# Projecting the 257th keys and values of all sixteen groups once a layer, in a two-layer perceiver kernel on one Trainium2 core

## The chip, the core and the metric

The kernel runs on one core of one Trainium2 chip. The metric is the device time of one execution in microseconds (us). Five engines work side by side, each with its own queue: TensorE (PE; its weight loads are shown apart as PEld), VectorE (DVE), ScalarE (ACT), GpSimd (POOL), and SyncE (SP), which issues most of the transfers. Semaphores order them. TensorE writes into eight PSUM banks, which DVE or ACT empty.

## What is computed

64 batch items go through two layers. Each layer is a cross-attention of 32 queries to 257 context rows (16 heads of 8), a self-attention over the 32 queries, and a mixture of 8 experts of which each token takes 2. All is float32. The part that the change touches is this one:

```python
x            (64, 32, 128)
ctx_1024     (64, 257, 128)          # the same context in both layers
mask         (64, 1, 32, 257)        # layer 0 only
K = ctx @ Wk.T + bk ; V = ctx @ Wv.T + bv      # per layer, 257 rows an item
P = softmax(Q K^T / sqrt(8)  [masked in layer 0])
x = x + (P V) @ Wo.T + bo
```

257 is 256 + 1: the last key and the last value of each item do not fit the tiles of 128, and the kernel treats them apart, as a "tail".

## The kernel before

The 64 items are 16 groups of 4 (`NG`, `GB`). A **job** is one group in one layer: jobs 0 to 15 are layer 0, jobs 16 to 31 layer 1. Three jobs are in flight (`STREAMS`); job n uses the buffers n % 3, and job n - 3 is its predecessor in them. Each job is a chain of **steps** that pass from engine to engine:

- `kproj` (2 matmuls of 128x512, ACT empties into `KT`), `vproj` (8 of 128x128, ACT empties into `V`): keys and values of the first 256 rows from `ctxT`, which a transfer brought.
- `kvtail`: two matmuls with the 4 last context rows of the group (columns 1024 to 1027 of `ctxT`); DVE adds the bias and writes the four keys into column 256 of `KT`, then copies the four values to `vt`.
- `ln`, `lnT`, `qproj`, `bq`: the queries. `lnT` is a DVE instruction (`xn`), a transpose on PE and a copy on ACT.
- `scores` (4 a job, each four matmuls of 32 rows, side by side in four row groups, into four banks), `soft` (16 a job: DVE takes the maximum, ACT the exponential), `ptrans`, `pv`.
- `tailV`: the weights of key 257, scaled on ACT by `vt` and added by DVE.
- `sel`, `rT`, `norm`, `oproj`: normalize, project out. Then the self-attention (`qk`, `kself`, `vself`, in layer 0 also `lines`, `linesN`, `linesU`, `linesT`, `jlines`; `sscore`, `snorm`, `sptrans`, `spv`, a second `norm` and `oproj`), and `route`, the choice of experts.

The experts work on parts of 8, 8, 8 and 5 groups, with rows sorted by expert through DRAM (`scat`, `gath` on POOL; tiles `tT`, `tup`, `tdown`), and for the last three groups as dense tiles, each expert on all rows.

The order of all steps on each engine is made ahead of the run. A list scheduler (`list_schedule`) walks through the steps with a duration for each (`step_parts`), what each needs (`all_tasks`), and a priority from tables of numbers (`STICK`, `EAGER`, `BONUS`, `WHEN` and others). Its result is five fixed queues and the bank of each step. On the chip each engine goes through its queue in that order and waits on semaphores; a step that is not ready holds up all behind it on its engine.

Lines that the text comes back to: L842 loads `ctxT`, and waited for `kvtail_done`, `v_done` and `kT_done` of the predecessor; L1096 and L1097 are the two matmuls of `kvtail`, L1399 and L1401 its two DVE instructions; L1115 is `scores`, L1426 and L1430 the DVE part of `soft`; L1416 is the `xn` of `lnT`; L995 is `linesN` on POOL, a power of 16 columns; L1018 and L1021 are `norm` on POOL, on which the `oproj` at L1158 waits; L1039 is `scat`; L1504 is `gap` of `route`.

Of the kernel before, what the change touches and what calls it, by code (L numbers as in the profile page):

```python
# [30 lines left out]
GB = 4  # L31
# [89 lines left out]
def step_parts(kind, n, m):  # L121
# [4 lines left out]
        "kvtail": ((PE, .365), (DVE, .25)), "ln": ((DVE, .54), (POOL, .79)), "xpb": ((POOL, .43),),  # L126
# [27 lines left out]
FIRST = {("kproj", PE): (5.8, 9.5, 13.0), ("ln", DVE): (5.8, 9.5, 13.0), ("xpb", POOL): (5.8, 9.5, 13.0),  # L154
# [10 lines left out]
def all_tasks():  # L165
# [19 lines left out]
    def attention(n):  # L185
# [5 lines left out]
        if again:  # L191
            add("ctx", n, 0, ("kproj", p, 1, VACT), ("vproj", p, 1, VACT), ("kvtail", p, 0, DVE))
# [9 lines left out]
        add("kvtail", n, 0, ("kproj", n, 1, PE))  # L202
# [5 lines left out]
        for b in range(GB):  # L208
            add("scores", n, b, *([] if b else [("bq", n, 0, POOL), ("kproj", n, 1, VACT), ("kvtail", n, 0, DVE)]))
            for u in range(NGR * b, NGR * b + NGR):  # L210
                add("soft", n, u, ("scores", n, b, PE), *([] if u or l else [("mask", n, 0, DVE)]))
# [5 lines left out]
        add("tailV", n, 0, ("soft", n, U - 1, VACT), act=[("kvtail", n, 0, DVE), ("bo", 0, 0, DVE)],  # L217
# [252 lines left out]
def build_order():  # L470
# [17 lines left out]
    for x in by_start:  # L488
        if takes[x]:
# [77 lines left out]
def perceiver(nc, x_d, ctx_d, mask_d, wsq_d, blob0_d, blob1_d, const_d, bcol_d, brow_d, rows_d, made_d, out_d):  # L567
# [10 lines left out]
    with ExitStack() as ctx:  # L578
# [1133 lines left out]
```

## Time and profile before

| | |
|---|---|
| median of 3 runs | 963.7 us (961.56 to 964.31) |
| the profiled execution | 964.35 us, its span 962.5 us |
| busy share: PE, PEld, DVE, ACT, POOL | 90%, 73%, 72%, 73%, 65% |
| granted TensorE clock, mean | 0.977 of full speed |
| transfers | 108.99 MB, 113 GB/s on the mean |

The span goes from the first to the last instruction of the profiled execution; 1.85 us of its time lie around it. A matmul of float32 shows as two records. "Busy" of a group is the union of its records, and matmuls overlap each other, so that the busy times of two lines that follow each other can't be added to a time on the clock; the distance from start to start can. "Idle before ... <-" names what ended an engine's idle time.

### The profile page before, as it was taken

How to read it: one execution, taken by the hardware profiler on the slowest of the kernel's cores; microseconds unless marked ns; L12 is line 12 of the kernel's file. 1: busy time of each engine (PE TensorE's matmuls, PEld its weight loads, DVE VectorE, ACT ScalarE, POOL GpSimd, SP SyncE). 2: the span in 40 equal slices, each digit the busy share in tenths (PEclk: the TensorE clock that was granted, in tenths of full speed). 3: DMA queues.
4: the chain of work that ended last, by engine and by line, in shares of the span. 5: the costliest groups of instructions: out<-in, count | busy, mean ns of one | idle time of the engine just before them, and what ended most of it. 6: DMA issues, size and time to landing. Idle time of an engine off the chain costs nothing.

```text
span 962.5 us, 28826 instructions
## 1 busy us (share of the span) xinstructions
PE 865.0 (90%) x9934; PEld 699.2 (73%) x9934; DVE 692.8 (72%) x2269; ACT 705.6 (73%) x2309; POOL 625.7 (65%) x835
## 2 busy tenths in 40 slices
PE   6996989988986999988898999998889999999997
PEld 4675766666764788866666888776666888887897
DVE  3776767776866878787686687797775866665685
ACT  4995788887985956887878767888889785764522
POOL 5587687887798965688658722586578444662540
PEclk9998898998998999999999999999999999999999
DMA  9821110111141267221014176121041355777786
GB/s 254 238 59 31 45 46 23 47 46 45 45 144 35 80 190 202 62 58 45 9 36 145 44 211 180 37 73 54 23 167 34 115 148 174 245 205 235 230 266 202
DMA packets 69485, 108.99 MB, mean 113 GB/s; under 512 B 8608, under 2 KB 48928, under 8 KB 69216
## 3 DMA queue, kind: packets, MB, share of 16 engines
q1 hardware_dynamic: 65632, 99.55, 34.7%
q0 software_dynamic: 3712, 7.61, 2.7%
q8 instruction: 83, 1.36, 0.6%
q14 instruction: 58, 0.48, 0.2%
HBM read 93.63 MB, written 13.50 MB: 111 GB/s over the span
## 4 chain that ended last, share of the span: by engine, by line
PE 49%; ACT 15%; DVE 14%; POOL 12%; issue 7%; DMA 2%; SPq 1%; DVEq 0%; POOLq 0%; ACTq 0%
PE bank L1247 7%; PE bank L1255 7%; PE bank L1122 5%; ACT P L1290 4%; PE bank L1197 4%; PE bank L1115 4%; PE bank L1135 4%; PE bank L1089 3%; ACT PT L1301 3%; ACT P L1293 3%; POOL rows L1039 2%; PE bank L1082 2%; PE bank L1214 2%; POOL lnn L995 2%; ACT P L1322 1%
## 5 line engine op out<-in xcount | busy, mean ns | idle before, releaser
L1122 PE MATMUL bank<-cst,P 128*128 128x128 f32 x1024 | 155.0, 281 | 12.2 <-ACT P L1290 5.5
L1301 ACT COPY PT<-bank 128x512 f32<-128x512 f32 x256 | 155.4, 614 | 13.0 <-PE bank L1122 10.0
L1293 ACT ACTIVATE P<-bank,nmax 128x257 f32<-128x257 f32 x256 | 128.1, 509 | 29.9 <-DVE nmax L1430 29.5
L1290 ACT ACTIVATE P<-P,nmax 128x257 f32<-128x257 f32 x256 | 134.2, 528 | 19.9 <-DVE nmax L1426 19.9
L1122 PEld LDWEIGHTS bank<-cst,P 128*128 128x128 f32 x1024 | 115.0, 144 | 46.0 <-issue 25.2
L1426 DVE CUSTOM_DVE_ANT_0 P<-bank,maskb,mscale 128x257 f32<-128x257 f32 x256 | 111.2, 476 | 11.4 <-PE bank L1115 11.1
L1115 PE MATMUL bank<-KT,spread 32*128 32x257 f32 x1024 | 92.4, 433 | 20.2 <-issue 6.4
L1430 DVE TENSOR_REDUCE nmax<-bank 128x1 f32<-128x257 f32 x256 | 95.9, 413 | 14.1 <-PE bank L1115 13.8
L1255 PE MATMUL bank<-blob,hT 128*128 128x128 f32 x696 | 96.4, 280 | 6.3 <-DVE hT L1588 4.4
L1255 PEld LDWEIGHTS bank<-blob,hT 128*128 128x128 f32 x696 | 85.2, 191 | 14.8 <-issue 9.6
L1247 PE MATMUL bank<-xgT,blob 128*128 128x128 f32 x688 | 91.4, 278 | 4.3 <-issue 2.3
L1247 PEld LDWEIGHTS bank<-xgT,blob 128*128 128x128 f32 x688 | 82.9, 192 | 8.3 <-issue 4.0
L968 POOL TENSOR_TENSOR spread<-qs,cst 128x512 f32<-128x512 f32 x64 | 66.6, 1041 | 33.7 <-ACT qs L1314 17.7
L1018 POOL TENSOR_TENSOR On<-On 128x256 f32<-128x256 f32 x64 | 46.7, 730 | 58.7 <-DVE On L1462 58.0
L1049 POOL DMA_INDIRECT yb<-made,row x58 | 57.4, 990 | 34.5 <-DVE xall L1618 14.3
L1082 PE MATMUL bank<-ctxT,wsq 128*128 128x512 f32 x128 | 67.2, 621 | 7.6 <-DMA ctxT<-ctx_in 7.2
L1115 PEld LDWEIGHTS bank<-KT,spread 32*128 32x128 f32 x1024 | 42.8, 187 | 42.9 <-issue 29.0
L1135 PE MATMUL bank<-PT,V 128*32 128x128 f32 x2048 | 69.8, 278 | 1.6 <-ACT PT L1301 1.6
L1039 POOL DMA_INDIRECT rows<-xnall,row x58 | 59.6, 1027 | 16.1 <-issue 13.4
L1089 PE MATMUL bank<-wsq,ctxT 128*128 128x128 f32 x512 | 68.9, 281 | 0.4 <-ACT xgT L1356 0.2
L1367 ACT ACTIVATE hT<-bank,blob 128x128 f32<-128x128 f32 x128 | 36.7, 376 | 41.0 <-PE bank L1247 39.9
L1089 PEld LDWEIGHTS bank<-wsq,ctxT 128*128 128x128 f32 x512 | 62.3, 194 | 3.6 <-issue 2.0
(153 smaller groups left out, 2187.3 us busy)
## 6 DMA issues: line engine op xcount, KB each, us to landing
blob<-blob_in SPq DMA_DIRECT2D x64, 578.0 KB, 4.3
blob<-blob_in SPq DMA_DIRECT2D x46, 384.0 KB, 3.6
ctxT<-ctx_in SPq DMA_DIRECT2D x32, 514.0 KB, 3.8
maskb<-mask_in SPq DMA_DIRECT2D x64, 128.5 KB, 2.8
xg<-rows SPq DMA_DIRECT2D x86, 64.0 KB, 3.0
made<-yt SPq DMA_DIRECT2D x86, 64.0 KB, 2.8
rows<-xg SPq DMA_DIRECT2D x2, 1472.0 KB, 13.2
wsq<-wsq_in SPq DMA_DIRECT2D x1, 1032.0 KB, 6.1
```

The source lines that it names most:

```text
L1082: nc.tensor.matmul(ps[:, :], w(f"k{l}"), ctxT[s][:, m * 512:m * 512 + 512], start=True, stop=True).then_inc(full, 1)
L1089: ins = nc.tensor.matmul(ps[:, k * 128:k * 128 + 128], ctxT[s][:, a:a + 128], w(f"v{l}"), start=True, stop=True)
L1115: nc.tensor.matmul(bank[bank_of[step, g]][:, 0:SK], BQ[s][rows, m, :, :], KT[s][rows, m, :], start=True, stop=True, tile_position=(32 * g, ...
L1122: ins = nc.tensor.transpose(ps[:, k * 128:k * 128 + 128], P[s][:, 2 * m + k // 2, (k % 2) * 128:(k % 2) * 128 + 128], ident)
L1135: ins = nc.tensor.matmul(ps[32 * g:32 * g + 32, 128 * b:128 * b + 128], V[s][:, 2 * b + k, 32 * g:32 * g + 32], PT[:, place_of[n, b][0], ( ...
L1247: ins = nc.tensor.matmul(ps[:, k * 128:k * 128 + 128], blob[q % NW][:, k * 128:k * 128 + 128], tokens, start=True, stop=True)
L1255: ins = nc.tensor.matmul(ps[:, 0:128], hT[:, q % NH, k * 128:k * 128 + 128], blob[q % NW][:, 512 + 128 * k:640 + 128 * k], start=(k == 0), ...
L1290: nc.scalar.activation(P[s][:, m, :], P[s][:, m, :], ACT.Exp, bias=nmax[s][:, m:m + 1], scale=-1.0, accum_out=sums[s][:, m:m + 1]).then_in ...
L1293: nc.scalar.activation(P[s][:, m, :], ps[:, 0:SK], ACT.Exp, bias=nmax[s][:, m:m + 1], accum_out=sums[s][:, m:m + 1]).then_inc(exp_done[s], 1)
L1301: nc.scalar.copy(PT[:, where, m % 2 * 512:m % 2 * 512 + 512], ps[:, :]).then_inc(pt_done[s], 1)
L1426: nc.vector.tensor_tensor_reduce(P[s][:, m, :], ps[:, 0:SK], mbias[s][:, b, :], mscale[s][:, b:b + 1], LOWEST, ALU.add, ALU.min, nmax[s][: ...
L1430: nc.vector.tensor_reduce(nmax[s][:, m:m + 1], ps[:, 0:SK], X, ALU.max, negate=True).then_inc(max_done[s], 1)
```

## The change

The 64 last context rows (16 groups of 4) become 64 columns `ctail` of the weight tensor `wsq`, and come with its first load, which grows from 384 to 448 columns. `ctxT` shrinks from 1028 to 1024 columns. `kvtail` is now one step a layer: two matmuls of 64 columns, and two DVE instructions of 64 columns into `ktail` and `vtail`, kept for the layer. It no longer waits for a `ctxT`. Layer 0's is the first step of PE's queue; layer 1's stands among the steps of job 8. Each job gets a new step `ktail` on DVE: a copy of its four keys, SBUF to SBUF, into column 256 of its `KT`. It may overwrite that column only when the predecessor's last `scores` have been computed, so it waits for the last bank of that step. `tailV` reads `vtail`. The load of `ctxT` no longer waits for a `kvtail`.

Three small work tiles of the sort now share one buffer (`early`). All tables of the scheduler have new numbers, so the five queues are ordered anew all over.

```diff
-        "kvtail": ((PE, .365), (DVE, .25)), "ln": ((DVE, .54), (POOL, .79)), "xpb": ((POOL, .43),),
+        "kvtail": ((PE, .36), (DVE, .4)), "ktail": ((DVE, .15),), "ln": ((DVE, .54), (POOL, .79)), "xpb": ((POOL, .43),),
...
-            add("ctx", n, 0, ("kproj", p, 1, VACT), ("vproj", p, 1, VACT), ("kvtail", p, 0, DVE))
+            add("ctx", n, 0, ("kproj", p, 1, VACT), ("vproj", p, 1, VACT))
...
-        add("kvtail", n, 0, ("kproj", n, 1, PE))
+        if n == NUMBER[l, 0]:
+            add("kvtail", n, 0, *([("scores", NUMBER[0, NG // 2], 0, PE)] if l else []))
+        add("ktail", n, 0, ("kvtail", NUMBER[l, 0], 0, DVE), *([("scores", p, GB - 1, PE)] if again else []))
...
-STICK = 0.3053
-EAGER, REACH, LAG = 0.00477, 0.0066, -9.24
+STICK = 2.3765
+EAGER, REACH, LAG = 678.77954, 0.0085, -0.8
...
-WFIRST = 3 * 128
+WFIRST = 3 * 128 + NG * GB
...
-        ctxT = each("ctxT", [128, GB * KM + GB])
+        ctxT = each("ctxT", [128, GB * KM])
...
-        vt = each("vt", [128, 2, GB])
+        ktail = [sb(f"ktail{l}", [128, NG, GB]) for l in range(2)]
+        vtail = [sb(f"vtail{l}", [128, NG, GB]) for l in range(2)]
...
-                wait(sp, kvtail_done[s], i * 2)
                 wait(sp, v_done[s], i * 2)
                 wait(sp, kT_done[s], i * 2)
...
-                    pe.wait_ge(ctx_in[s], i * 16 + 16)
-                    t = GB * KM
-                    nc.tensor.matmul(ps[:, 0:4], w(f"k{l}"), ctxT[s][:, t:t + GB], start=True, stop=True)
-                    nc.tensor.matmul(ps[:, 4:8], w(f"v{l}"), ctxT[s][:, t:t + GB], start=True,
+                    half = NG * GB
+                    nc.tensor.matmul(ps[:, 0:half], w(f"k{l}"), w("ctail"), start=True, stop=True)
+                    nc.tensor.matmul(ps[:, half:2 * half], w(f"v{l}"), w("ctail"), start=True,
                                      stop=True).then_inc(full, 1)
...
-                        pe.wait_ge(kvtail_done[s], at(i, 2, 2))
+                        pe.wait_ge(ktail_done[s], at(i, 1, 1))
...
+                elif kind == "ktail":
+                    dve.wait_ge(kvtail_done, 2 * l + 1)
+                    if i:
+                        wait_full(dve, ("scores", n - STREAMS, GB - 1), NGR - 1)
+                    nc.vector.tensor_copy(KT[s][:, :, KM], ktail[l][:, g, :]).then_inc(ktail_done[s], 1)
```

Three places show how the queues changed. In these rows a buffer's number says whose stream it is (`KT1`: jobs 1, 4, 7 and so on), except for the banks.

**PE, start of the program.** Before:

```order
L1082 MATMUL bank0<-ctxT0,wsq 128x512
L1082 MATMUL bank1<-ctxT0,wsq 128x512
L1096 MATMUL bank2<-ctxT0,wsq 128x4
L1097 MATMUL bank2<-ctxT0,wsq 128x4
L1101 MATMUL bank3<-cst,xn0 128x128
L1089 MATMUL bank4<-wsq,ctxT0 128x128 x4
```

And of the changed kernel:

```order
L1099 MATMUL bank0<-wsq 128x64
L1100 MATMUL bank0<-wsq 128x64
L1086 MATMUL bank1<-ctxT0,wsq 128x512
L1086 MATMUL bank2<-ctxT0,wsq 128x512
L1104 MATMUL bank3<-cst,xn0 128x128
L1093 MATMUL bank4<-wsq,ctxT0 128x128 x4
```

The tail step went from behind `kproj` to the front, ahead of anything that needs `ctxT`. Of the 32 such pairs of matmuls in the queue before, two stand in this one.

**DVE, around the `route` of job 8, whose first instructions are MAX and `gap`.** Before:

```order
L1480 TENSOR_TENSOR P0<-bank2,cst 128x512
L1489 TENSOR_REDUCE nmax0<-P0 128x16
L1502 MAX top82<-bank5 128x8
L1504 TENSOR_TENSOR gap<-top82 128x1
L1506 MAX_INDEX at82<-top82,bank5 128x8
L1508 TENSOR_TENSOR chosen1<-at82,cst 128x16
L1513 TENSOR_TENSOR either1<-chosen1 128x8
L1518 TENSOR_TENSOR counted1<-counted1,either1 128x8
L1467 TENSOR_TENSOR xall<-bank3,xpb1 128x128
L1416 TENSOR_SCALAR xn2<-xall,mv2,rstd2 128x128
```

And of the changed kernel, first a few rows ahead of that `route`, where the COPY of `KT1` is the new step of job 13 and the ISA rows are `soft` of job 10:

```order
L1419 BN_STATS st62<-xall 128x6
L1421 BN_AGGR mv2<-st62 128x2
L1411 COPY KT1<-ktail0 128x4
L1436 ISA P1,nmax1<-bank4,maskb1,mscale1 128x257
L1436 ISA nmax1 128x1
L1426 TENSOR_SCALAR xn0<-xall,mv0,rstd0 128x128
```

and then the `route` itself:

```order
L1436 ISA P1,nmax1<-bank6,maskb1,mscale1 128x257
L1436 ISA nmax1 128x1
L1426 TENSOR_SCALAR xn2<-xall,mv2,rstd2 128x128
L1512 MAX top82<-bank6 128x8
L1514 TENSOR_TENSOR gap<-top82 128x1
L1516 MAX_INDEX at82<-top82,bank6 128x8
```

`xn2`, the first `lnT` of job 11, stood behind the whole `route` of job 8 and an `oproj`; it now stands ahead of them. The copy for job 13 stands just ahead of the last four `soft` of its predecessor, job 10. So do 26 of the 29 copies for jobs 3 to 31; the other three stand one or two `soft` earlier or one later.

**POOL, around the first `linesN` of job 1.** Before:

```order
L990 TENSOR_TENSOR P1<-P1 128x96
L968 TENSOR_TENSOR spread1<-qs1,cst 128x512
L995 TENSOR_TENSOR lnn1<-lss1,cst 128x16
L1018 TENSOR_TENSOR On0<-On0 128x256
L1021 TENSOR_TENSOR On0<-On0 128x128
L1018 TENSOR_TENSOR On2<-On2 128x256
L1021 TENSOR_TENSOR On2<-On2 128x128
```

And of the changed kernel:

```order
L994 TENSOR_TENSOR P1<-P1 128x96
L1022 TENSOR_TENSOR On0<-On0 128x256
L1025 TENSOR_TENSOR On0<-On0 128x128
L999 TENSOR_TENSOR lnn1<-lss1,cst 128x16
L1022 TENSOR_TENSOR On2<-On2 128x256
L1025 TENSOR_TENSOR On2<-On2 128x128
L1003 TENSOR_TENSOR lp1<-P1,lrn1 128x16x6
```

The `norm` of job 0 (`On0`) stood behind the power of job 1 and now stands ahead of it; `spread1`, which stood ahead of both, comes later.

## Rows read from the trace of the kernel before

**Rows 1.** The page's head: busy time and share of the span.

```profile
PE 865.0 (90%) x9934; PEld 699.2 (73%) x9934; DVE 692.8 (72%) x2269; ACT 705.6 (73%) x2309; POOL 625.7 (65%) x835
```

**Rows 2.** Stretches: length, busy (records) of PE, PEld, DVE, ACT, POOL; clock; DMA.

```profile
0.00:545.00 545.00, 476.40 (x5450) 368.55 (x5454) 388.79 (x1300) 424.27 (x1357) 413.37 (x535) 0.96 0.30 84
545.00:962.50 417.50, 388.61 (x4496) 330.62 (x4484) 304.01 (x969) 281.31 (x954) 212.32 (x301) 1.00 0.49 151
```

**Rows 3.** The page's chain that ended last, by engine.

```profile
PE 49%; ACT 15%; DVE 14%; POOL 12%; issue 7%; DMA 2%; SPq 1%; DVEq 0%; POOLq 0%; ACTq 0%
```

**Rows 4.** That chain in order of time: the first and last `kvtail` of 12.

```profile
19.92 0.18 PE bank L1096 x2
20.10 0.22 PE bank L1097 x2
...
781.68 0.39 PE bank L1096 x2
782.06 0.22 PE bank L1097 x2
```

**Rows 5.** PE's timeline at 18 to 21 us: start, length, instruction.

```profile
18.61 0.72 PE L1115 MATMUL bank<-KT,spread 32*128 32x257 f32 x8
19.76 0.35 PE L1096 MATMUL bank<-ctxT,wsq 128*128 128x4 f32 x2
19.96 0.36 PE L1097 MATMUL bank<-ctxT,wsq 128*128 128x4 f32 x2
20.19 1.02 PE L1089 MATMUL bank<-wsq,ctxT 128*128 128x128 f32 x7
```

**Rows 6.** PE's timeline at 72 us: matmuls of 128 columns.

```profile
72.02 0.38 PE L1162 MATMUL bank<-xnT,wsq 128*128 128x128 f32 x2
72.24 0.39 PE L1163 MATMUL bank<-xnT,wsq 128*128 128x128 f32 x2
```

**Rows 7.** DVE's groups: `kvtail`, and small operations on SBUF (busy, mean ns; idle before).

```profile
L1399 DVE TENSOR_SCALAR KT<-bank,bcol 128x4 f32<-128x4 f32 x32 | 7.0, 217 | 8.5 <-PE bank L1097 8.1
L1401 DVE COPY vt<-bank 128x4 f32<-128x4 f32 x32 | 4.8, 151 | 0.0
L1504 DVE TENSOR_TENSOR gap<-top 128x1 f32<-128x1 f32 x32 | 16.0, 499 | 1.1
L1518 DVE TENSOR_TENSOR counted<-counted,either 128x8 f32<-128x8 f32 x29 | 7.1, 245 | 1.3
```

**Rows 8.** `gap` alone: ns min/median/max.

```profile
L1504 DVE TENSOR_TENSOR gap<-top x32: 159/198/1479, 89.5 to 941.4; 128x1 f32<-128x1 f32 x32
```

**Rows 9.** Timeline of all engines at 293 to 297 us.

```profile
293.25 1.05 POOL L1039 DMA_INDIRECT rows<-xnall,row  x1 [0.20 <-issue]
293.94 1.48 DVE L1504 TENSOR_TENSOR gap<-top 128x1 f32<-128x1 f32 x1
294.33 1.06 POOL L1012 TENSOR_TENSOR P<-P,nmax 128x512 f32<-128x512 f32 x1
296.88 0.45 PE L1101 MATMUL bank<-cst,xn 128*128 128x128 f32 x1 [4.01 <-DVE xn L1416]
```

**Rows 10.** Timeline of all engines at 75 to 80 us.

```profile
75.35 2.91 POOL L995 TENSOR_TENSOR lnn<-lss,cst 128x16 f32<-128x16 f32 x1
79.64 0.46 PE L1158 MATMUL bank<-wsq,On 128*128 128x128 f32 x2 [3.27 <-POOL On L1021]
```

**Rows 11.** Stretches around these two waits, columns as in rows 2.

```profile
76.40:80.90 4.50, 0.50 (x3) 0.37 (x3) 3.27 (x8) 0.18 (x1) 4.34 (x6) 1.00 0.42 117
80.90:87.80 6.90, 5.58 (x24) 4.75 (x25) 3.06 (x9) 1.58 (x6) 4.07 (x10) 0.51 0.00 1
296.90:300.20 3.30, 2.03 (x7) 1.46 (x8) 2.16 (x5) 0.90 (x3) 2.79 (x4) 0.50 0.06 20
```

**Rows 12.** PE's first work, in the timeline.

```profile
5.65 3.75 PE L1082 MATMUL bank<-ctxT,wsq 128*128 128x512 f32 x4 [5.65 <-DMA ctxT<-ctx_in]
```

**Rows 13.** The view of transfers: the first load of `wsq` (KB, us to landing).

```profile
wsq<-wsq_in SPq DMA_DIRECT2D x1, 192.0 KB, 2.7
```

More of the change, by code:

```diff
@@ L153 @@
 FILLS = tuple(FREED) + ("scores", "rT", "qk", "tup")
-FIRST = {("kproj", PE): (5.8, 9.5, 13.0), ("ln", DVE): (5.8, 9.5, 13.0), ("xpb", POOL): (5.8, 9.5, 13.0),
+FIRST = {("kvtail", PE): (5.8,), ("kproj", PE): (5.8, 9.5, 13.0), ("ln", DVE): (5.8, 9.5, 13.0), ("xpb", POOL): (5.8, 9.5, 13.0),
          ("mask", POOL): (9.5, 13.0, 20.0), ("bo", PE): (18.0,)}
@@ L208, in attention @@
         for b in range(GB):
-            add("scores", n, b, *([] if b else [("bq", n, 0, POOL), ("kproj", n, 1, VACT), ("kvtail", n, 0, DVE)]))
+            add("scores", n, b, *([] if b else [("bq", n, 0, POOL), ("kproj", n, 1, VACT), ("ktail", n, 0, DVE)]))
             for u in range(NGR * b, NGR * b + NGR):
@@ L216, in attention @@
                 add("pv", n, b // 2, ("ptrans", n, 2 * b + 1, VACT), *([] if b > 1 else [("vproj", n, 1, VACT)]))
-        add("tailV", n, 0, ("soft", n, U - 1, VACT), act=[("kvtail", n, 0, DVE), ("bo", 0, 0, DVE)],
+        add("tailV", n, 0, ("soft", n, U - 1, VACT), act=[("bo", 0, 0, DVE)],
             dve=[("pv", n, PAIRS - 1, PE)])
@@ L554 @@
+WHEN = [7594.33, -1717.93, -6146.2, 1444.84, -5598.01, -1799.57, -7277.52, 174.92, 2531.28, 3362.54, 4673.78, 1063.0,
+        643.28, -18.11, 964.06, -3652.08, 3006.62, -1649.2, 5722.17, -1439.05, 1200.55, -1209.66, -2597.86, -5741.81,
+        -3787.33, -5521.1, -2494.2, 1045.17, 9782.75, -5487.19, -11343.74, 8322.78]
+WHEN_PART = [1075.03, -1523.13, -2458.06, -14316.07, -8614.36, -2518.43, -9272.63]
+LAG_TILE = [52.24, 252.52, 0.87, -330.61, -159.64, 15.71, -69.27]
 WCOL = {}
 _at = 0
-for _n, _w in (("k0", 128), ("v0", 128), ("q0", 128), ("q1", 128), ("k1", 128), ("v1", 128), ("o0", 128), ("o1", 128),
+for _n, _w in (("k0", 128), ("v0", 128), ("q0", 128), ("ctail", NG * GB), ("q1", 128), ("k1", 128), ("v1", 128), ("o0", 128), ("o1", 128),
@@ L694, in perceiver @@
         gates = sb("gates", [128, NP - NS, E_N])
-        over = sb("over", [128, E_N, GMAX])
+        early = sb("early", [128, E_N * GMAX * 3])
+        over = early[:, 0:E_N * GMAX].rearrange("p (e g) -> p e g", e=E_N)
         held = sb("held", [128, E_N])
@@ L1309, in _ @@
                             On[s][:, :, b, :], ps[:, 128 * b:128 * b + 128].rearrange("p (j s) -> p j s", j=J),
-                            ACT.Copy, scale=vt[s][:, i % 2, b:b + 1])
+                            ACT.Copy, scale=vtail[l][:, g, b:b + 1])
                     ins.then_inc(tail_done[s], 1)
```

123 lines of the change are left out of this document (60 added, 63 removed).

## The prediction

> **What bounds the kernel now.** I read the head of the page first. PE is busy for 865.0 us of 962.5, the other engines for 65 to 73% [rows 1], so PE stands still for 97.5 us in all and is the first suspect. The stretches divide that: up to 545 us PE is busy for 476.40 of 545.00 us (87%) beside an ACT at 78%, a POOL at 76% and a DVE at 71%, and the granted clock is 0.96; after 545 us it is busy for 388.61 of 417.50 (93%) with the clock at 1.00 [rows 2]. A mean of 0.96 from the two levels 2.4 and 1.2 GHz is about 8% of 545 us at the lower one, some 44 us, which gives PE 22 us less work. Then the chain that ended last: 49% of it is PE, 15% ACT, 14% DVE, 12% POOL [rows 3]. So PE bounds the second part nearly alone. In the first part the jobs pass from engine to engine and several of them end the waits in turn.
>
> **What is removed on PE.** A `kvtail` goes from 19.76 us to the start of the next matmul at 20.19 us [rows 5], 0.43 us. It stands 32 times in the queue, and 30 of them go. The two that are left have 64 columns. The trace has no matmul of that width; one of 128 columns takes 0.22 us from start to start (72.02 to 72.24) [rows 6], and one of 4 columns about as much (19.96 to 20.19) [rows 5], so the new pair costs 0.44 us from either side. Layer 0's goes first in the queue and needs only `wsq`, while PE stands until 5.65 us for `ctxT` [rows 12]: hidden. Saved on PE: 32 x 0.43 - 0.44 = 13.3 us, or 10.4 us with the 0.34 us that most of them have on the chain [rows 4].
>
> How much of this reaches the end? The least is what stood on the chain: 12 of the 32 steps, from 0.40 us for the first to 0.61 us for the last and 0.34 us for each of the ten between [rows 4], 4.4 us. The most is 13.3 us. By the trace 22 of the steps run before 545 us and 10 after. I take the ten whole (4.3 us), since PE has 93% there, and the 22 by half (4.7 us), since elsewhere the engine that PE waits for must be sooner too. **Term: -9.0 us (-4.4 to -13.3).**
>
> A rule of the Trainium skill speaks against this: its page "Perfetto Trace Analysis", section "Identifying the Most-Contended Engine", says that the busy time of matmuls is a bad measure of how full TensorE is, and that the weight loads' busy share should be taken. By it PE has 73%, the same as ACT and DVE, and only the chain's 4.4 us would be gained. The weighing is in the rival below.
>
> **DVE.** The two instructions of `kvtail` go: 7.0 + 4.8 = 11.8 us busy, and 8.1 us in which DVE waited for their matmuls [rows 7]. Added are four instructions of 64 columns, about 1 us, and 32 copies of four elements from SBUF to SBUF. No row has such a copy. The least is the same copy from PSUM, 0.151 us; the most is the mean of `gap`, 0.499 us for one element on SBUF [rows 7], whose median is 0.198 and whose longest is 1.479 us [rows 8]. `counted`, eight elements on SBUF, has 0.245 us [rows 7]. I take 0.30, near `counted` and with a little of `gap`'s stretch: 9.6 us. So -11.8 + 1.0 + 9.6 = -1.2 us of DVE, between -6.0 and +5.2. DVE holds 14% of the chain [rows 3], so -0.8 to +0.7 us at the end; I take 0.
>
> The copy also adds a wait. It stands ahead of the predecessor's `soft` 12 and waits for the fourth bank of `scores`, where that `soft` waits for the first. Behind it in the queue are four `soft`, behind these the `ptrans` on PE. But the four groups run side by side: all eight records of one `scores` take 0.72 us [rows 5], while eight of 257 columns one after the other would take about 8 x 0.22 = 1.8 us, from 0.11 us a record of 128 columns [rows 6]. So the fourth bank is full within some hundredths of the first, and the wait is nearly the one that `soft` has anyway: 0, at most 29 x 0.1 x 0.14 = 0.4 us.
>
> **Start and transfers.** The first load of `wsq` grows by 32 KB. At 2.7 us for 192 KB [rows 13] this makes `ctxT`, issued behind it, later by at most 0.45 us; most of that time is not volume, so I take +0.2 us. Later `ctxT` loads lose a wait, but they still wait for `v_done`, and PE waits for none of them. No cost and no gain.
>
> **The new order.** This is the unknown. Two of its moves meet the two longest waits that PE has behind its start. At 75.35 us POOL computes a power for 2.91 us; the `norm` of job 0 stands behind it, and PE waits 3.27 us for its `oproj` [rows 10]. PE is busy for 0.50 us of that stretch of 4.50, and after it the granted clock is 0.51 for 6.90 us [rows 11]: the level of 1.2 GHz, which costs half the stretch, 3.4 us. In the new queue that `norm` stands ahead of the power. At 293.94 us `gap` takes 1.48 us, lying beside two POOL operations that end at 294.30 and 295.39 us, and the `xn` of job 11 stands behind it: PE waits 4.01 us [rows 9], and the clock then is 0.50 for at least 3.30 us [rows 11], 1.6 us lost. In the new queue `xn` stands ahead of `gap`. Together at most 3.27 + 4.01 + 3.4 + 1.6 = 12.3 us; at the other end nothing, or a loss, where other steps come late instead. I take a third, -4 us, since ACT and POOL stand at 76 to 78% in this part and are next in line.
>
> **Sum.** 964.35 (the profiled execution: span 962.5 and 1.85 around it) - 9.0 + 0 + 0.2 - 4.0 = 951.5 us. That execution lies 0.65 us above the median of 963.7, so I predict 951 us.
>
> **Rivals.**
>
> *Only the chain counts.* PE's records overlap and it is less full than it looks; the other engines set the pace in all but the second part. For it: the first 545 us, where three engines have over 70% [rows 2]. Against: after 545 us the others have 73, 67 and 51%, and PE's idle time there is only 28.9 us. Time: 964.35 - 4.4 - 0.65 = 959 us. Chance 0.20. This is what the rule on weight loads in "Perfetto Trace Analysis" would give.
>
> *The whole gain.* 13.3 us on PE and the 12.3 us of the two waits: 964.35 - 25.6 - 0.65 = 938 us. Each long wait before 545 us was followed by a low clock, so fewer of them pay twice. Against: 12.3 us supposes that nothing takes their place. Chance 0.10.
>
> *The new order opens as many waits as it closes.* Each of the two cost 5 to 7 us with its low clock; two new ones take the 13 us back. Nothing in the profile of before speaks against it; the queue's moves are too many to follow. Time 964 us (961 to 967). Chance 0.14, a quarter of it beyond the upper bound of no change.
>
> *The copy blocks DVE: slower.* The old DVE pair read PSUM and never took long (means of 217 and 151 ns); `gap`, on SBUF, was held for 1.48 us beside POOL [rows 7, 9]. The copy reads and writes SBUF, and POOL is busy for 65% of the span. If each of the 29 copies waits for one POOL operation of 1.06 us [rows 9], just ahead of four `soft`, and all of that reaches PE, it costs 29 x 1.06 - 29 x 0.37 = +20 us, and the time is 964.35 + 20 - 9 - 0.65 = 975 us. It decides from about (9 + 4 + 2.9) / 29 = 0.55 us a copy on the path, over the 0.37 us of the removed pair. Against: `gap`'s median of 0.198 us [rows 8], and DVE's 28% of idle time, which takes up most. Chance 0.08. The Trainium skill has the mechanism: "SBUF — State Buffer", section "SBUF: two separate sides", says that VectorE and GpSimd share a pair of ports under an exclusive lock, so that a float32 copy from SBUF to SBUF waits for the whole GpSimd instruction. By that rule, `gap`'s row agrees.
>
> That the change does not take the work away can be left out: the queue shows two pairs of matmuls for 32.
>
> **How the numbers follow.** The likeliest case has 0.48, with its own range of 944 to 957 us. 0.3% (2.9 us) is about what a measurement of this kernel can tell from no change: 960.8 to 966.6 us. Faster: 0.48 + 0.20 + 0.10 = 0.78. Same: 0.10. Slower: 0.04 + 0.08 = 0.12. The range of 941 to 963 us holds the likeliest case, the chain's, and the nearer parts of the whole gain and of no change, about 0.8.
>
> **What would show it.** PE has 120 records less (30 pairs of two matmuls, two records each), and its busy time falls by up to 17 us, as the records of a pair cover 0.56 us (19.76 to 20.32) [rows 5]. PE's idle time stays at 90 to 98 us; if it grows by over 10 us, the new order is at fault. The waits of 3.27 and 4.01 us are gone, and the half-clock time before 545 us is under 44 us. The copy's mean is 0.2 to 0.4 us; a mean over 0.5 with `soft` late behind it would prove the last rival. If the time is near 959 us with PE's idle time grown by some 8 us spread over many short waits, the chain's rival holds. The prediction is wrong if the two waits come back elsewhere, or if ACT or POOL take over as what PE waits for.

## The result: slower by 1%

The changed kernel takes 974.85 us (median of 4 runs, 972.35 to 981.76) where the kernel before takes 963.47 us beside it (4 runs). The ratio is 1.0106, with a 95% interval of 1.0067 to 1.0144. The prediction of 951 us, range 941 to 963, was wrong in its sign. The profiled execution took 972.35 us, its span is 970.6 us, and the mean granted clock 0.974.

The page's head after, to be read beside [rows 1]:

```profile
PE 861.4 (89%) x9814; PEld 688.2 (71%) x9814; DVE 691.6 (71%) x2241; ACT 709.4 (73%) x2309; POOL 625.5 (64%) x835
```

The stretches after, columns as in [rows 2]:

```profile
0.00:545.00 545.00, 468.07 (x5324) 355.15 (x5325) 379.81 (x1281) 421.29 (x1344) 409.62 (x532) 0.96 0.28 83
545.00:970.60 425.60, 393.30 (x4492) 333.06 (x4490) 311.79 (x961) 288.09 (x967) 215.88 (x305) 1.00 0.49 150
```

And the chain after, as [rows 3]:

```profile
PE 44%; DVE 18%; ACT 17%; POOL 10%; issue 7%; DMA 2%; SPq 1%; DVEq 0%; POOLq 0%; ACTq 0%
```

PE has 120 records less, as the diff says, and 3.6 us less busy time. But its idle time went from 97.5 to 970.6 - 861.4 = 109.2 us. The chain says the same in another way: PE's share fell from 49 to 44%, and DVE and ACT took it.

The parts of the change that the prediction priced at nothing can be read next. DVE's groups after, as [rows 7]: the copy of four keys and `gap`.

```profile
L1514 DVE TENSOR_TENSOR gap<-top 128x1 f32<-128x1 f32 x32 | 11.1, 346 | 1.1
...
L1411 DVE COPY KT<-ktail 128x4 f32<-128x4 f32 x32 | 8.2, 262 | 10.3 <-PE bank L1118 10.2
```

The copy alone, ns min/median/max, as [rows 8]:

```profile
L1411 DVE COPY KT<-ktail x32: 151/173/1132, 7.4 to 785.9; 128x4 f32<-128x4 f32 x32
```

PE's first work after, as [rows 12]: start, length, and in brackets the wait before it.

```profile
4.12 0.69 PE L1099 MATMUL bank<-wsq 128*128 128x64 f32 x2 [4.12 <-DMA wsq<-wsq_in]
4.60 0.64 PE L1100 MATMUL bank<-wsq 128*128 128x64 f32 x2
5.57 3.78 PE L1086 MATMUL bank<-ctxT,wsq 128*128 128x512 f32 x4 [0.34 <-DMA ctxT<-ctx_in]
```

The copy's mean is 0.262 us. The new pair of layer 0 takes 0.48 us from start to start (4.12 to 4.60) and not 0.22, but it runs while `ctxT` is on its way, and the first `kproj` starts at 5.57 us for 5.65. The two long waits of [rows 9, 10] are gone or short, in PE's timeline after:

```profile
79.74 0.46 PE L1161 MATMUL bank<-wsq,On 128*128 128x128 f32 x2 [1.23 <-POOL On L1025]
...
330.43 0.30 PE L1104 MATMUL bank<-cst,xn 128*128 128x128 f32 x1 [2.83 <-DVE xn L1426]
```

The second row is the longest wait for an `xn` that is left, so nothing here looks like a loss. It stands in the middle of a stretch where one is plain. That stretch before:

```profile
300.00:345.00 45.00, 41.49 (x494) 31.90 (x492) 35.56 (x130) 38.27 (x130) 39.83 (x51) 0.97 0.26 70
```

and after:

```profile
300.00:345.00 45.00, 35.90 (x387) 26.07 (x388) 29.33 (x101) 30.51 (x96) 39.09 (x49) 0.89 0.12 36
```

PE, DVE and ACT all lose 5.6 to 7.8 us of work there and the clock falls to 0.89. The last `scat` of the first expert part comes at 345.6 us after and came at 325.6 before, so the tiles of that part cannot fill PE. This was the first suspect.

### The profile page after: what moved, and what is told of

Same layout as the page of the kernel before. It is cut to its first block, busy times and chain, and to the rows that moved or that the text cites. A ratio compares the mean times of both kernels' runs of the same rounds, so it can differ in the third digit from the quotient of the medians.

```text
span 970.6 us, 28555 instructions
## 1 busy us (share of the span) xinstructions
PE 861.4 (89%) x9814; PEld 688.2 (71%) x9814; DVE 691.6 (71%) x2241; ACT 709.4 (73%) x2309; POOL 625.5 (64%) x835
## 4 chain that ended last, share of the span: by engine, by line
PE 44%; DVE 18%; ACT 17%; POOL 10%; issue 7%; DMA 2%; SPq 1%; DVEq 0%; POOLq 0%; ACTq 0%
PE bank L1250 8%; PE bank L1258 7%; PE bank L1125 4%; PE bank L1200 4%; ACT P L1293 4%; PE bank L1118 3%; ACT PT L1304 3%; PE bank L1138 3%; ACT P L1296 3%; POOL rows L1043 2%; PE bank L1217 2%; POOL lnn L999 2%; DVE P L1436 2%; PE bank L1093 2%; ACT P L1325 2%
## 5 line engine op out<-in xcount | busy, mean ns | idle before, releaser
L1304 ACT COPY PT<-bank 128x512 f32<-128x512 f32 x256 | 152.8, 606 | 17.6 <-PE bank L1125 16.0
L1125 PEld LDWEIGHTS bank<-cst,P 128*128 128x128 f32 x1024 | 117.6, 145 | 49.4 <-issue 28.1
L1296 ACT ACTIVATE P<-bank,nmax 128x257 f32<-128x257 f32 x256 | 125.2, 501 | 29.9 <-DVE nmax L1440 29.3
L1258 PEld LDWEIGHTS bank<-blob,hT 128*128 128x128 f32 x696 | 85.0, 191 | 12.8 <-issue 9.1
L1250 PEld LDWEIGHTS bank<-xgT,blob 128*128 128x128 f32 x688 | 82.9, 192 | 10.2 <-issue 5.5
```

The lines of the kernel that those rows point to most:

```text
L1125: ins = nc.tensor.transpose(ps[:, k * 128:k * 128 + 128], P[s][:, 2 * m + k // 2, (k % 2) * 128:(k % 2) * 128 + 128], ident)
L1250: ins = nc.tensor.matmul(ps[:, k * 128:k * 128 + 128], blob[q % NW][:, k * 128:k * 128 + 128], tokens, start=True, stop=True)
L1258: ins = nc.tensor.matmul(ps[:, 0:128], hT[:, q % NH, k * 128:k * 128 + 128], blob[q % NW][:, 512 + 128 * k:640 + 128 * k], start=(k == 0), ...
L1296: nc.scalar.activation(P[s][:, m, :], ps[:, 0:SK], ACT.Exp, bias=nmax[s][:, m:m + 1], accum_out=sums[s][:, m:m + 1]).then_inc(exp_done[s], 1)
L1304: nc.scalar.copy(PT[:, where, m % 2 * 512:m % 2 * 512 + 512], ps[:, :]).then_inc(pt_done[s], 1)
```

## Experiments

"Before" was run again beside each set: 965.18, 966.64, 964.4 and 965.16 us in the four jobs. All ratios are to it.

### Which part of the change costs: four kernels

**e1: the projection with its copies, in the old order.** The changed kernel, with the queues and banks of before; only 30 `kvtail` steps are gone and each job has its copy where its `kvtail` stood on DVE. Against the changed kernel nothing but the queues and the banks differs.

```diff
-        orders, bank_of, place_of = build_order()
+    gone = {("kvtail", n, 0) for n in range(NJ) if n not in (0, NG)}
+    orders[PE] = [t for t in orders[PE] if t not in gone]
...
+        mine.append(("ktail", t[1], 0))
...
+    orders[DVE] = mine
```

> The tail projected once a layer, but in the five queues of the kernel before: its 30 other kvtail pairs are taken out of PE's queue, and in DVE's queue the copy of four keys stands where the two kvtail instructions stood. If the new order of the queues is what costs (theory 'order'), this is faster than before by the 4 to 13 us that I had taken for the removed pairs: 950 to 959 us. If the copy on DVE is what costs (theory 'copy'), it costs here too: 966 us or more. If PE's time in the pairs is worth nothing, 961 to 966 us.

Measured: 965.61 us, ratio 1.0001 (0.9978 to 1.0024). The work is taken away and the time stays. Its stretches:

```profile
0.00:545.00 545.00, 468.63 (x5340) 357.83 (x5341) 390.27 (x1279) 421.75 (x1350) 410.72 (x531) 0.96 0.29 84
545.00:962.00 417.00, 387.78 (x4475) 327.99 (x4473) 302.71 (x963) 284.71 (x960) 215.34 (x305) 1.00 0.49 151
```

PE is busy 8.6 us less in all (856.4 for 865.0) and the span is 961.8 for 962.5 us: PE's idle time took over nearly the whole of it.

That zero is a net of two things, since e1 has the copies too. In this order they are held longer than in the changed kernel: 12.8 us in all, mean 0.400 us, longest 3.11 us. The longest, with what POOL does meanwhile:

```profile
321.46 1.05 POOL L987 TENSOR_TENSOR spread<-qs,cst 128x512 f32<-128x512 f32 x1
321.98 3.11 DVE L1426 COPY KT<-ktail 128x4 f32<-128x4 f32 x1
322.45 0.61 POOL L1050 COPY tails<-P 128x512 f32<-128x512 f32 x1
323.03 1.03 POOL L994 TENSOR_TENSOR spread<-rsum,cst 128x512 f32<-128x512 f32 x1
324.03 1.04 POOL L1044 TENSOR_TENSOR P<-P,rsum 128x512 f32<-128x512 f32 x1
```

Before, DVE's two instructions in that place:

```profile
320.69 0.13 DVE L1399 TENSOR_SCALAR KT<-bank,bcol 128x4 f32<-128x4 f32 x1
320.73 0.15 DVE L1401 COPY vt<-bank 128x4 f32<-128x4 f32 x1
```

The copy ends at 325.09 us, just behind the last of four POOL operations that follow each other without a break (325.07). It is on e1's chain:

```profile
322.07 3.03 DVE KT L1426
```

All copies together hold 3.25 us of that chain. The `gap` just ahead of this one comes 1.2 us later than before (318.87 for 317.67), the first `tup` of the first expert part 2.7 us later (336.7 for 334.0), and by the last part this is made up (842.5 for 842.7). The repeat c1, below, has the same copy at 3.107 us. So from e1 alone the removed pairs could still be worth 3 us or so, with the copies taking it back; e1 without the copies was not run. What decides it is r1, below.

**e2: the changed kernel without the copies** of jobs 3 to 31 (column 256 of `KT` keeps the keys of jobs 0 to 2; that part of the result is left out).

```diff
-                        pe.wait_ge(ktail_done[s], at(i, 1, 1))
+                        pe.wait_ge(ktail_done[s], 1)
...
                 elif kind == "ktail":
+                    if i:
+                        continue
```

> The changed kernel without the copies of jobs 3 to 31 and without their wait; column 256 of KT keeps the keys of the first three jobs, so key 257 is left out of the computation for the others. 'Order': no change that can be told from the changed kernel, 971 to 977 us. 'Copy': most of the loss goes, 965 us or less.

Measured: 976.1 us, 1.0096 (1.0063 to 1.0129), as slow as the whole change. In this order the copy and its wait of 10.2 us cost nothing that can be told; the difference from the changed kernel is uncertain by some 5 us.

**e3: the pairs put back.** In the changed kernel the second `kproj` of each job first does two matmuls of four columns into its bank.

```diff
+                    if m == 1:
+                        nc.tensor.matmul(ps[:, 0:4], w(f"k{l}"), ctxT[s][:, 0:4], start=True, stop=True)
+                        nc.tensor.matmul(ps[:, 4:8], w(f"v{l}"), ctxT[s][:, 0:4], start=True, stop=True)
```

> The changed kernel with two matmuls of 4 columns put ahead of the second kproj of each job, into the same bank, which kproj then overwrites: PE's work of the removed pairs is back, 32 x 0.43 = 13.8 us, with no wait and nothing on DVE. If PE's time counts in full, 986 to 989 us; if half of it or less counts, because the queues wait for each other, 975 to 981 us; if it is worth nothing, 972 to 976 us.

Measured: 972.62 us, 1.0087 (1.0052 to 1.0121). The head of its page shows that the work is there, 12.7 us of PE. Against the 974.85 us of the changed kernel it costs nothing that can be told; the difference is uncertain by some 6 us either way, which excludes the full 13.8 us but not a third of it:

```profile
PE 874.1 (90%) x9942; PEld 704.3 (73%) x9942; DVE 689.5 (71%) x2241; ACT 710.2 (73%) x2309; POOL 625.6 (64%) x835
```

**e4: the new steps with the old tables** in the list scheduler, all eight of them; the diff shows the first.

```diff
-STICK = 2.3765
+STICK = 0.3053
-EAGER, REACH, LAG = 678.77954, 0.0085, -0.8
+EAGER, REACH, LAG = 0.00477, 0.0066, -9.24
...
```

> The changed kernel with the scheduler's tables of the kernel before, so that the scheduler orders the new steps by the old numbers (the new step ktail has none of its own). A third order of the same work. 'Order': the time lies elsewhere than the changed kernel's 974 us by more than 5 us, and nearer to e1 if the old numbers still give a good order. 'Copy': it stays within 5 us of the changed kernel, since the same copies run in it.

Measured: 1038.47 us, 1.0742 (1.071 to 1.0775). With the steps the same, the queues alone move the time by 7%.

So the projection with its copies is worth 0 in the old order (e1), the copies and the pairs cost nothing that can be told in the new one (e2, e3), and the loss of 1% is the new order with its banks (after against e1).

### Where the new order loses: five spliced kernels

These kernels have the steps of the change, and their queues put together: up to a seam in the scheduler's own count of time one order, behind it the other. "Old" is the order of e1. The banks are assigned anew for each.

```diff
+    early = {t for t, v in begin.items() if v < cut}
+    orders = {e: [t for t in first[e] if (*t, e) in early] + [t for t in then[e] if (*t, e) not in early]
+              for e in range(NE)}
```

h1, old to 345 and new behind it:

> The changed kernel with its queues put together from two orders. The order of before (without its 30 removed steps) holds for every step that starts by 345 us in the scheduler's own count, which is about 355 to 360 us on the chip; behind that the order of after holds. Theory A: the loss of the new order arises before that point, at 300 to 345 us, where the scatters of part 0 come 20 us later than before (last one at 345.6 for 325.6 us) and PE has only attention steps whose xn, P and banks come late. Then this kernel is as fast as before, 963 to 967 us, and its counterpart h2 keeps the whole loss, 972 to 976 us. Theory B: the loss is in the second half (7 us lost at 495 to 533 us and 6 at 720 to 850): this kernel 970 to 976 us, h2 963 to 967 us. If the seam itself opens a hole, both lie above 972 us, and the PE timeline at about 360 us shows it.

h2, new to 345 and old behind it:

> The counterpart of h1: the order of after for the steps that start by 345 us in the scheduler's count, then that of before. Theory A (loss before the seam): 972 to 976 us. Theory B (loss behind it): 963 to 967 us.

h3, old to 620 and new behind it:

> As h1 with the seam at 620 us of the scheduler's count: the order of before up to the middle of the second layer, then that of after. Theory A (all of the loss lies by 345 us): 963 to 967 us. If part of the loss is in the stretch of 720 to 850 us, where the step-aligned times show after falling 6 us behind: 969 to 972 us.

h4, new to 620 and old behind it:

> The counterpart of h3: the order of after up to 620 us of the scheduler's count, then that of before. Theory A: the same as h2, 972 to 976 us. If the loss is in the stretch of 720 to 850 us: 966 to 969 us.

h5, new to 450 and old behind it:

> As h2, with the seam at 450 us of the scheduler's count, where the two orders stand 20 steps apart (66 at 345). The step-aligned times of after and before are equal at 455 to 513 us. If the loss of the new order lies behind that point only (5 us at 500 to 560, 3 us at 720 to 850), this kernel is as fast as before: 963 to 967 us. If the first 450 us hold part of it: 969 us or more, unless the seam itself costs, which the PE timeline at 450 to 500 us would show.

| | us | ratio (95%) |
|---|---|---|
| h1 | 978.15 | 1.0112 (1.0052 to 1.0172) |
| h2 | 984.18 | 1.0188 (1.0133 to 1.0243) |
| h3 | 969.13 | 1.0035 (1.001 to 1.0061) |
| h4 | 971.73 | 1.0051 (1.0021 to 1.0081) |
| h5 | 968.68 | 1.0044 (1.0024 to 1.0065) |

Theory A, that all of the loss lies in the stretch of 300 to 345 us, falls: h3 avoids that stretch and still loses 0.35%, h4 and h5 contain it and lose only 0.4 to 0.5%. The two halves at 620, 0.35 and 0.51%, add up to 0.86%, near the whole of 1.06%. How much later than before the expert parts start, read from the traces (us):

| first tile of | part 0 | part 1 | part 2 | part 3 | end of span |
|---|---|---|---|---|---|
| before, at | 334 | 548 | 749 | 843 | 962.5 |
| after | +19.7 | +3.0 | +8.1 | +16.2 | +8.1 |
| h3 | -0.4 | +2.0 | +1.9 | +10.7 | +1.4 |
| h4 | +21.0 | +8.0 | +13.0 | +11.4 | +10.4 |
| e1 | +2.7 | +2.8 | +1.6 | -0.2 | -0.7 |
| c1, the same kernel as e1 | +3.0 | +6.9 | +7.2 | +5.6 | +4.8 |

Each row is one execution, and the last two show how far two executions of one kernel lie apart: up to 6 us. Differences of that size in the table say little by themselves; the 20 us at part 0 and the 11 to 16 us at part 3 stand clear of it.

Of the 20 us by which the new order is late at the first tiles, 17 are back by part 1. My reading, which no run tests, is that PE then has less left to do beside the tiles. A lag at one step is no loss by itself; only what never comes back is one. h1 and h2 show what a queue costs that continues a state which it was not made for: at 345 the two orders stand 66 steps apart; h2 is slower than either whole, and h1 no faster than the new order by itself. At 450 they stand 20 steps apart and at 620 fourteen; what those seams cost is not measured and is part of h3, h4 and h5.

### The two waits of the order term

**m1** is e1 with the two moves on which the prediction's order term rests.

```diff
+    for e, step, behind in ((DVE, ("lnT", 11, 0), ("route", 8, 0)), (POOL, ("norm", 0, 1), ("linesN", 1, 0))):
+        orders[e].remove(step)
+        orders[e].insert(orders[e].index(behind), step)
```

> The kernel of e1 (one projection a layer, the queues and banks of before) with two steps moved by hand, the two moves that the prediction's order term rested on: on DVE the first lnT of job 11 goes ahead of the route of job 8 (it stood behind gap, and PE waited 4.01 us for its xn), and on POOL the norm of job 0 goes ahead of the power of job 1 (PE waited 3.27 us for its oproj). Nothing else differs, so this is the term by itself. The prediction's term: the two waits and the half-clock stretches behind them are worth at most 12.3 us and a third of that at its own estimate, so 953 to 961 us against 965 for e1. The rival: the engines behind them only wait for the next late step, and the gain is under 2 us: 963 to 966 us.

Measured: 968.45 us, 1.0029 (1.0007 to 1.0051): no gain, and against e1 no difference or a small loss. PE's timeline in **c1** (e1 once more, below) has the waits as before:

```profile
78.44 0.46 PE L1176 MATMUL bank<-wsq,On 128*128 128x128 f32 x2 [3.27 <-POOL On L1040]
79.66 0.77 PE L1176 MATMUL bank<-wsq,On 128*128 128x128 f32 x2 [0.76 <-POOL On L1040]
...
298.24 0.45 PE L1119 MATMUL bank<-cst,xn 128*128 128x128 f32 x1 [4.01 <-DVE xn L1441]
...
300.73 0.45 PE L1119 MATMUL bank<-cst,xn 128*128 128x128 f32 x1 [0.82 <-DVE xn L1441]
```

and in m1:

```profile
79.81 0.46 PE L1179 MATMUL bank<-wsq,On 128*128 128x128 f32 x2 [2.54 <-POOL On L1043]
83.91 0.77 PE L1179 MATMUL bank<-wsq,On 128*128 128x128 f32 x2 [3.64 <-POOL On L1043]
...
299.77 0.30 PE L1122 MATMUL bank<-cst,xn 128*128 128x128 f32 x1 [2.75 <-DVE xn L1444]
...
303.72 0.45 PE L1122 MATMUL bank<-cst,xn 128*128 128x128 f32 x1 [2.00 <-DVE xn L1444]
```

The second pair is the plainest: 4.01 + 0.82 = 4.83 us before, 2.75 + 2.00 = 4.75 us now. The first pair got worse, 4.03 to 6.18 us, and POOL's timeline in m1 says why:

```profile
78.41 0.72 POOL L1040 TENSOR_TENSOR On<-On 128x256 f32<-128x256 f32 x1 [2.11 <-DVE On L1490]
79.21 0.45 POOL L1043 TENSOR_TENSOR On<-On 128x128 f32<-128x128 f32 x1
79.62 2.92 POOL L1017 TENSOR_TENSOR lnn<-lss,cst 128x16 f32<-128x16 f32 x1
82.50 0.72 POOL L1040 TENSOR_TENSOR On<-On 128x256 f32<-128x256 f32 x1
83.31 0.46 POOL L1043 TENSOR_TENSOR On<-On 128x128 f32<-128x128 f32 x1
```

The `norm` was moved ahead of the power, but its own input came late: POOL stood for 2.11 us in front of it, a time in which the power used to run. The power then held up the next `norm`, and with it the next `oproj`.

### What PE's time is worth

**c1** repeats e1 beside the others.

> The same kernel as e1 once more, as a control for the three beside it and for m1 and d1, which came from another job. If the first measurement of e1 holds, its ratio to before is again within 0.3% of 1: 962 to 968 us. If it comes out at about 1.003, as m1 did, then m1 is no slower than e1, and the projection by itself costs 2 or 3 us rather than nothing.

Measured: 966.03 us, 1.0005 (0.9985 to 1.0026). The zero of e1 holds.

**r1** takes four times as much from PE as the change does, in the kernel of e1 and c1, with the same copies. The ACT steps read what is there twice and stay as long; the other half of the keys and values are copies.

```diff
-                    nc.tensor.matmul(ps[:, :], w(f"k{l}"), ctxT[s][:, m * 512:m * 512 + 512],
+                    nc.tensor.matmul(ps[:, 0:KM], w(f"k{l}"), ctxT[s][:, m * 512:m * 512 + KM],
...
-                    for k in range(4):
+                    for k in range(2):
...
```

> The kernel of e1 with less matmul work: each kproj does 256 of its 512 columns and each vproj two of its four matmuls; ACT reads what there is twice, so that its instructions stay as long, and the keys and values of the other half are copies. That takes 64 x 0.45 and 128 x 0.22, some 57 us, from PE and nothing from another engine, about four times what the change took away. The prediction's price (whole behind 545 us, half before) makes that a gain of over 30 us: below 935 us. If PE's time is worth nothing in taking away, because the other engines' steps come no sooner, less than 8 us: 957 to 965 us. About half the price, as d1 found in adding: 935 to 945 us.

Measured: 969.58 us, 1.0065 (1.0032 to 1.0099), no gain at all. The two shortened groups, and the transposes and `scores`, in c1:

```profile
L1140 PE MATMUL bank<-cst,P 128*128 128x128 f32 x1024 | 155.7, 282 | 16.8 <-ACT P L1308 9.1 <-ACT P L1311 4.8 <-ACT P L1340 1.2
...
L1133 PE MATMUL bank<-KT,spread 32*128 32x257 f32 x1024 | 91.7, 429 | 22.0 <-issue 4.3 <-DVE nmax L1451 3.2 <-ACT P L1311 2.9
...
L1108 PE MATMUL bank<-wsq,ctxT 128*128 128x128 f32 x512 | 68.9, 281 | 0.2
L1101 PE MATMUL bank<-ctxT,wsq 128*128 128x512 f32 x128 | 67.1, 620 | 6.8 <-DMA ctxT<-ctx_in 6.4 <-ACT P L1340 0.4
```

and in r1:

```profile
L1140 PE MATMUL bank<-cst,P 128*128 128x128 f32 x1024 | 159.6, 287 | 24.1 <-ACT P L1309 14.4 <-ACT P L1312 6.3 <-ACT P L1341 1.3
...
L1133 PE MATMUL bank<-KT,spread 32*128 32x257 f32 x1024 | 94.4, 441 | 34.7 <-issue 9.0 <-DVE nmax L1452 5.9 <-ACT P L1312 4.6
...
L1108 PE MATMUL bank<-wsq,ctxT 128*128 128x128 f32 x256 | 41.4, 293 | 0.3 <-ACT xgT L1375 0.2
L1101 PE MATMUL bank<-ctxT,wsq 128*128 128x256 f32 x128 | 39.9, 408 | 8.3 <-DMA ctxT<-ctx_in 7.9 <-ACT P L1341 0.5
```

The two groups are 27.2 + 27.5 = 54.7 us shorter. PE waits longer ahead of the others (16.8 to 24.1 and 22.0 to 34.7 us), their own instructions get longer, and the mean clock falls from 0.972 to 0.961. PE's idle time grows from 107.1 to 144.4 us. The lower clock can hide a part of the gain: r1 spends 75.1 us at the lower level and c1 54.8, which by my estimate is 10 us of PE's work. Even if all of these 10 us were added back, 54.7 us of PE would be worth 6.5 us, or 1.6 us for the change's 13.3.

The chain too can be held against this. In c1 the two shortened lines hold 31 us of it (24.0 and 7.3 us), and half of that was worth nothing. By engine, c1 and then r1:

```profile
PE 41%; ACT 17%; DVE 16%; POOL 14%; issue 7%; DMA 3%; SPq 1%; POOLq 0%; DVEq 0%; ACTq 0%
...
PE 37%; POOL 19%; DVE 18%; ACT 14%; issue 8%; DMA 3%; SPq 1%; POOLq 0%; DVEq 0%; ACTq 0%
```

The same holds for the second part, where PE is nearest to full. c1 and then r1, columns as in [rows 2]:

```profile
545.00:960.00 415.00, 388.70 (x4508) 328.17 (x4499) 302.37 (x961) 286.16 (x966) 217.87 (x309) 1.00 0.50 152
...
545.00:960.00 415.00, 377.47 (x4434) 320.67 (x4434) 302.96 (x961) 286.67 (x966) 218.12 (x308) 0.99 0.49 152
```

PE is 11.2 us less busy there, and from the first `tup` of part 1 to the end both take 412.9 us (554.4 to 967.3 and 554.7 to 967.6).

**d1, d3, d4** add pairs of matmuls of four columns ahead of `kproj` and `vproj`, in the kernel of e1: four a job (d1), eight a job in jobs 7 to 13 (d3), eight a job in jobs 16 to 22 (d4). The diff is that of d3.

```diff
+                    for _ in range(2 * (7 <= n < 14)):
+                        nc.tensor.matmul(ps[:, 0:4], w(f"k{l}"), ctxT[s][:, 0:4], start=True, stop=True)
+                        nc.tensor.matmul(ps[:, 4:8], w(f"v{l}"), ctxT[s][:, 0:4], start=True, stop=True)
```

> The kernel of e1 with four pairs of matmuls of four columns a job, one ahead of each kproj and vproj, written into banks that the step then fills: 128 pairs or, at 0.43 us, 55 us of PE. If PE's time is worth what the prediction took for it (half before 545 us, whole behind), this costs about 35 us or more: 1000 us or over. If PE has slack that such pairs fall into, as e1 and e3 say for a single pair a job: under 15 us, 965 to 980 us. Between the two the price of PE's time grows with the dose.

> As d1, but only in jobs 7 to 13 and twice as many pairs: 8 a job, 56 in all, 25 us of PE, between about 127 and 290 us. The step-aligned times of d1 grew to 18 us by 115 us, stayed there until 363 us and grew by 15 more by 700 us. If the stretch in between really takes PE's extra time for nothing: 962 to 970 us. If the price is the same everywhere (half, as d1's mean): 976 to 980 us.

> The same dose of 56 pairs in jobs 16 to 22, at about 406 to 560 us. By the step-aligned times of d1 this stretch takes over half of it: 975 to 985 us. If the price is one and the same everywhere, as much as d3; if d3 and d4 are both under 970 us, PE has slack everywhere and d1's 27 us came from its start alone.

The head of the page of d1:

```profile
PE 915.5 (92%) x10326; PEld 751.5 (76%) x10326; DVE 694.1 (70%) x2241; ACT 710.4 (71%) x2309; POOL 626.2 (63%) x835
```

of d3:

```profile
PE 881.2 (90%) x10038; PEld 712.3 (73%) x10038; DVE 687.1 (71%) x2241; ACT 708.2 (73%) x2309; POOL 627.0 (64%) x835
```

| | PE work by nominal time | PE busy, against c1 (e1 for d1; after for e3) | time | ratio (95%) |
|---|---|---|---|---|
| r1 | -54.7 us | -37.0 us | 969.58 | 1.0065 (1.0032 to 1.0099) |
| c1 | 0 | 0 | 966.03 | 1.0005 (0.9985 to 1.0026) |
| e3, on after | +13.8 (32 x 0.43) | +12.7 | 972.62, after 974.85 | 1.0087 against 1.0106 |
| d3 | +24 (56 x 0.43) | +21.0 | 975.75 | 1.0103 (1.0069 to 1.0137) |
| d4 | +24 | +22.5 | 980.34 | 1.0143 (1.0108 to 1.0179) |
| d1 | +55 (128 x 0.43) | +59.1 | 991.65 | 1.0279 (1.0235 to 1.0323) |

The price depends on the direction, and less on the place. Taking away is worth nothing (r1). At four or eight pairs a job each us costs 0.4 to 0.6 us of time. One pair a job costs nothing that can be told: in e3, and in before, which has its 30 pairs where e1 has none (965.18 us for 965.61). Whether the price of so small a dose is 0 or only smaller stays open. The rival of the place falls in its strong form: the early stretch takes 40% of its dose (10 of 24 us) and the late one 60% (14 of 24).

**d2** is the same on ACT: two copies of one element ahead of each ACT step of `kproj` and `vproj`, in e1.

```diff
+                    for k in range(2):
+                        nc.scalar.copy(spare[:, 8 * n + 2 * m + k:8 * n + 2 * m + k + 1], ps[:, k:k + 1])
```

> The counterpart of d1 on ACT: two copies of one element ahead of the ACT step of each kproj and vproj, 256 in all, 40 to 60 us at 0.16 to 0.23 us each (the cheapest rows of ACT have 0.21 us). If PE alone sets the pace, ACT with 27% of idle time takes most of it: under 15 us, below 980 us. If ACT sets the pace of the first half as much as PE does (P and bank releases by ACT end many of PE's waits): as much as d1 or more, over 985 us.

Measured: 969.28 us, 1.0040 (1.0016 to 1.0063). The dose came out smaller than expected: the copies overlap their neighbours, and ACT is busy for 719.8 us, 13.3 more than e1. That costs about 3.8 us, some 0.3 us for each, near the price of the larger doses on PE, while 12.7 us of PE in e3 cost nothing that can be told. That hints that ACT is nearer to setting the pace, but the two are not clear of each other's noise, so this one is inconclusive.

No version beats before: of the 16 runs only e1 and its repeat c1 are level with it.

## Why the prediction was wrong, by its steps

- **The PE term, taken as -9.0 us: the first step that failed, by its size.** The work went (120 records fewer, 8.6 us less busy in e1), and the kernel is level with before (1.0001, repeated 1.0005). That alone leaves room for the lower bound of -4.4, since e1's copies hold 3.25 us of its chain. r1 does not: with the same copies and four times as much taken away it is 3.5 us slower than c1 and not faster, and with the most that its lower clock can hide added back, 13.3 us of PE would be worth 1.6 us. Two reasons for the term fell. The bound took the steps of `kvtail` on the chain as certain gain, but a chain names one sequence of waits, and when it is shortened another ends last: r1 halves two lines that hold 31 us of c1's chain, and POOL and DVE take over the share that PE and ACT lose. And the ten steps behind 545 us were taken whole because PE is busy for 93% there, where r1 took 11.2 us off PE and gained nothing. "By half before 545 us" came near the price of adding a large dose, but the change is a taking away. The change's own PE busy time fell by 3.6 us and not by up to 17.
- **The order term, taken as -4 us (0 to -12.3): the second, wrong in its sign.** After against e1 it is 1.0106 against 1.0001, +10 us. The two waits went, as said, yet PE's idle time grew by 11.7 us, over the mark of 10 that the prediction had set for putting the new order at fault. m1 shows why the reading was at fault even where it was right: with nothing else moved, the waits passed to the next `oproj` and the next `xn`, and the gain was 0, not 4 to 12. A long wait in a tuned queue is the sum of what was late; a move shows where the lateness goes next. The other part, what new waits the new order opens, was called unknown and then priced from its gains alone. The range should have reached as far above as below.
- **DVE, taken as 0:** right, 692.8 to 691.6 us busy (forecast -1.2). The copy took 0.262 us for 0.30 taken; in e1's order it takes 0.400.
- **The copy's wait, taken as 0:** right in time (e2). By the profile it is 10.2 us in 13 waits; the two `soft` lines and the copy together wait 39.8 us for `scores`, and before it was 33.0 us with the wait for the matmuls of `kvtail`. Without the copies the time is the same.
- **The start, taken as +0.2 us:** `kproj` came 0.08 us sooner; nothing either way. The prediction says that its trace has no matmul of 64 columns; it has six, twelve records of 272 and 275 ns on the mean (`either` and `counted`, L1228 and L1229). Layer 0's new pair came out dearer than the 0.44 us taken, with 0.48 us from its first matmul to its second alone, and that is hidden in front of `ctxT`.
- **The rivals.** "The new order opens as many waits as it closes" had the right mechanism and stopped at 964 us: it opens more. "Only the chain counts" was nearer than the forecast for the PE term, and r1 shows that the chain is no floor for the gain. "The whole gain" is excluded by r1. "The copy blocks DVE" gave 975 us, which is the measured time, and is wrong all the same: without the copies the time stays. What it describes does occur, and for longer than the one POOL operation that it took, as the 3.11 us in e1 show. Half-clock time before 545 us did not fall: by the sum of the clock's records it is 47.8 us after and 44.4 before, and over the whole trace 51.2 and 44.4.

The Trainium skill's page "Perfetto Trace Analysis", section "Identifying the Most-Contended Engine", asks for the weight loads' busy share (73% here), beside MFU (the matmul FLOPs done, over the peak), in place of the matmuls' (90%). The runs agree with it so far that 55 us off the 90% engine gave nothing, though 24 us put onto it cost 10 to 14 us. The Trainium skill's page "SBUF — State Buffer", section "SBUF: two separate sides", has the lock that would have made the copy slow; the copy's longest of 1.132 us beside a median of 0.173 agrees that it is held now and then, and so does the copy of 3.11 us in e1. e2 shows that in the new order this cost no time that can be told.

**What stays open.** The loss of the order is localised only to both sides of 620 us, in about equal parts if the seam itself costs nothing, and not to single steps. Order and banks were not parted. How e1's zero divides between the pairs and the copies was not measured. Whether a queue made for the shorter PE work would turn it into time was not tried.

## What to carry to other kernels

When all engines stand at 65 to 90% in a fixed order, price work taken from one of them at nothing until the steps that it waits for come sooner too. The chain's share of it is no lower bound of the gain: here 31 us of the chain were halved for nothing. Before counting a wait as gain, look at what the moved step itself waits for and at the next step behind the one it passes. A queue that is ordered anew is a draw of its own, here +1% and +7% for two sets of tables over the same steps, and belongs in the range on both sides, at least as wide as everything else.

## What was not expected of the hardware

- Less work on PE lowered its granted clock: the eight executions of r1 have 0.951 to 0.970, the twelve of c1 0.970 to 0.975, and those of d3 and d4, with more work, 0.974 to 0.979. At half clock a part of the removed work comes back. Of 54.7 us taken off two groups, PE's busy time shows 37.0; by half the difference of the times at the lower level (75.1 and 54.8 us) about 10 us of the missing 17.7 are the clock's.
- A copy of four floats from SBUF to SBUF on DVE can be held through several POOL operations in a row. Three long ones end with POOL's work: 3.11 us in e1 (ends at 325.09, POOL's fourth operation at 325.07), 1.97 us in e1 (639.72, POOL's second at 639.68), 1.13 us after (307.07, POOL's one at 307.04). The medians are 0.165 and 0.173 us.
- A copy of one element on ACT costs little where it stands between others: 256 of them, 0.203 and 0.227 us each by their records, added 13.3 us to ACT's busy time.
